# The first loads of an attention and FFN kernel on one queue, the first remainders shared otherwise, six early matmuls for nine

## What was changed

K's eight chunks stay first on SP's queue, and x tile 0, the identity, x tile 1 and the mask now follow them there; ScalarE issues no load any more. GpSimd makes the first remainders of units 4 and 6, and VectorE those of the six others, all of them ahead of the statistics of x tile 0. `WAKE` goes from nine matmuls to six.

```diff
--- before.py
+++ after.py
@@ -37,7 +37,7 @@
 SLOTS = NT + 2
 
 EARLY = 5
-WAKE = 9
+WAKE = 6
 
 
 BY_DMA = NT * B - 2
@@ -49,7 +49,7 @@
 
 
 UNITS = [[], [], [], [], [0, 1], [2, 3], [4, 5], [6, 7]]
-FIRST_POOL_UNITS = (4,)
+FIRST_POOL_UNITS = (4, 6)
 DVE_UNITS = (1, 3, 5, 7)
 FIRST_FREE = {5: 1, 6: 2, 7: 3}
 NU = 2 * NC
@@ -354,7 +354,11 @@
                 load_kt(0, n)
             for n in range(NC, NU):
                 load_kt(0, n)
-            for j in range(1, 5):
+            load_x(0, 0)
+            sp.dma_start(ident[:], ident_in).then_inc(ident_in_sem, 16)
+            load_x(0, 1)
+            sp.dma_start(mask[:], mask_in).then_inc(mask_in_sem, 16)
+            for j in range(2, 5):
                 load_x(0, j)
             sp.dma_start(had[:], had_in).then_inc(had_in_sem, 16)
             for k in range(NC):
@@ -753,9 +757,6 @@
                     round_q(b, NT - 1)
                     item(b + 1, 4)
 
-            act.dma_start(x_raw[:, 0:1, :], x_rows[:, 0:1, :]).then_inc(x_in_sem[0], 16)
-            act.dma_start(mask[:], mask_in).then_inc(mask_in_sem, 16)
-            act.dma_start(ident[:], ident_in).then_inc(ident_in_sem, 16)
             for n in range(NU):
                 split_kt(0, n)
             act.wait_ge(ident_in_sem, 16)
@@ -995,13 +996,11 @@
                     nc.vector.tensor_tensor(y[:, i % 4, :], ffn_bank(b, i)[:], z[:, (NT * b + i) % RING, :], ALU.add).then_inc(last_y_done, 1)
 
             nc.vector.memset(w_tern[:, 0, :], 1.0).then_inc(wake_set, 1)
-            for n in range(NC):
-                split_kt(0, n)
+            for n in range(NU):
+                if n not in FIRST_POOL_UNITS:
+                    split_kt(0, n)
             statistics(0, 0)
             mean_variance(0, 0)
-            for n in range(NC, NU):
-                if n not in FIRST_POOL_UNITS:
-                    split_kt(0, n)
             dve.wait_ge(ident_in_sem, 16)
             statistics(0, 1)
             mean_variance(0, 1)
```

## The computation

```python
def layernorm(x):                       # over the last axis, eps = 1e-5
    return (x - mean(x)) / sqrt(var(x) + eps)

def xattn(Q, K):                        # Q: layernorm of x, K: ctx_1024
    scores = einsum('btd,bsd->bts', K, K)
    scores = scores * tril(ones)        # no softmax
    return Q + einsum('bts,bsd->btd', scores, Q)

def ffn(x, weight):
    xh = x @ hadamard(512)
    xq = quantize_rows_4bit(xh)         # scale = max|xh| / 7 of each row
    wq = ternary_rows(weight)           # -s, 0 or s, s = mean|w| of each row
    return einsum('bsi,oi->bso', xq, wq)

x = x + xattn(layernorm(x), ctx_1024)
x = x + ffn(layernorm(x), L0_ffn_weight)
```

## Baseline

| | |
|---|---|
| time, median of 3 runs | 278.16 us (277.8 to 278.19) |
| the profiled execution | 277.41 us, span of its records 275.6 us |
| TensorE matmul (PE) busy | 266.5 us, 97% of the span |
| VectorE (DVE) busy | 205.0 us, 74% |
| ScalarE (ACT) busy | 182.8 us, 66% |
| GpSimd (POOL) busy | 157.7 us, 57% |
| granted TensorE clock, mean | 1.000 |
| chain of waits, share of TensorE | 85% |

### Profiler output for the unedited kernel

The page is one execution under the profiler, slowest core; times in us unless marked ns, Lnnn a source line. Parts: engine busy times, 40 slices in busy tenths (PEclk is TensorE's granted clock), DMA queues, the critical chain, the costliest instruction groups (busy, mean ns, idle before and its releaser), DMA issues.

```text
span 275.6 us, 4580 instructions
## 1 busy us (share of the span) xinstructions
PE 266.5 (97%) x1425; PEld 208.8 (76%) x1425; DVE 205.0 (74%) x427; ACT 182.8 (66%) x324; POOL 157.7 (57%) x317
## 2 busy tenths in 40 slices
PE   7999999999999999999999999999999999999982
PEld 3988897677777887677788888767777788777741
DVE  2888989796876778696887767778687677765484
ACT  3669789767458458967646458877745845976650
POOL 0566992966875353496683563287587535341065
PEclk9999999999999999999999999999999999999999
DMA  7990779346535964456862990655853323336434
GB/s 220 368 384 10 210 151 158 73 117 197 139 87 161 218 216 98 96 133 149 125 148 73 278 280 19 109 114 143 190 125 87 90 46 76 58 59 131 80 106 179
DMA packets 66024, 39.30 MB, mean 143 GB/s; under 512 B 52816, under 2 KB 53200, under 8 KB 66000
## 3 DMA queue, kind: packets, MB, share of 16 engines
q1 hardware_dynamic: 65424, 38.35, 56.0%
q10 hardware_dynamic: 576, 0.66, 0.8%
HBM read 18.02 MB, written 8.39 MB: 96 GB/s over the span
## 4 chain that ended last, share of the span: by engine, by line
PE 85%; DMA 3%; issue 3%; ACT 2%; DVE 2%; POOL 2%; POOLq 0%; SPq 0%; ACTq 0%
PE ps_item L388 32%; PE ps_att L428 31%; PE ps_had L452 9%; PE ps_ffn L474 8%; POOL y L1068 2%; DMA ut<-uh 2%; DMA qt<-q 2%; PE ps_had L388 2%; PE ps_ffn L396 1%; PE ps_item L404 1%; ACT v L622 1%; PE ps_item L411 1%; PE ps_item L409 1%; DVE x_lo L815 1%; ACT x_hi L589 1%
## 5 line engine op out<-in xcount | busy, mean ns | idle before, releaser
L428 PE MATMUL ps_att<-x_hi,a_hi 128*128 128x512 f32 x144 | 58.5, 407 | 0.0
L428 PE MATMUL ps_att<-x_hi,a_lo 128*128 128x512 f32 x144 | 57.8, 401 | 0.0
L428 PE MATMUL ps_att<-x_lo,a_hi 128*128 128x512 f32 x144 | 56.8, 395 | 0.0
L1060 POOL TENSOR_SCALAR z_var<-z_sq 128x1 f32<-128x1 f32 x32 | 6.4, 201 | 87.7 <-ACT junk L601 87.4
L585 ACT ACTIVATE a_hi<-ps_item,rstd 128x512 fp32r<-128x512 f32 (+3 forms) x46 | 26.2, 577 | 39.4 <-DVE ps_item L793 31.7
L1068 POOL TENSOR_TENSOR y<-y,z 128x512 f32<-128x512 f32 x31 | 42.4, 1371 | 2.1 <-DVE y L856 2.1
L388 PE MATMUL ps_item<-kt_hi 128*128 128x512 f32 (+3 forms) x172 | 40.7, 358 | 0.0
L388 PE MATMUL ps_item<-kt_hi,kt_lo 128*128 128x512 f32 (+3 forms) x172 | 37.6, 340 | 0.0
L388 PE MATMUL ps_item<-kt_lo,kt_hi 128*128 128x512 f32 (+3 forms) x172 | 37.5, 340 | 0.0
L800 DVE SCALAR_TENSOR_TENSOR a_lo<-ps_item,rstd,a_hi 128x512 fp32r<-128x512 f32 (+3 forms) x46 | 27.8, 609 | 9.7 <-ACT a_hi L585 9.3
L452 PE MATMUL ps_had<-had_h,ut 128*128 128x256 f16 x256 | 33.5, 274 | 1.3 <-ACT ut L614 0.7
(11 more groups left out here) (82 smaller groups left out, 470.3 us busy)
## 6 DMA issues: line engine op xcount, KB each, us to landing
kt_raw<-ctx_dram SPq DMA_DIRECT2D x32, 256.0 KB, 5.3
x_raw<-x_dram SPq DMA_DIRECT2D x31, 256.0 KB, 3.3
out_dram<-y SPq DMA_DIRECT2D x31, 256.0 KB, 3.1
w_raw<-weight_dram SPq DMA_DIRECT2D x4, 256.0 KB, 7.2
ut<-uh SPq DMA_TRANSPOSE x31, 3.9
qt<-q SPq DMA_TRANSPOSE x30, 2.5
x_raw<-x_dram ACTq DMA_DIRECT2D x1, 256.0 KB, 4.1
out_dram<-y ACTq DMA_DIRECT2D x1, 256.0 KB, 2.1
```

What stands on the lines that cost most here:

```text
L428: last = nc.tensor.matmul(ps_att[i % 2][:], l[:, at:at + P], r[:, j, :], start=(n == 0), stop=(n == 3 * i + 2))
L1060: nc.gpsimd.tensor_scalar(z_var[:, at], z_sq[:, at], 1.0 / (D * LIFT * LIFT), EPS / (LIFT * LIFT), ALU.mult, ALU.add).then_inc(z_var_done, 1)
```

## Measured

The edit cost 0.75% of the run time.

The changed kernel took 280.01 us, median of 20 executions (278.15 to 282.57), against 277.89 us (276.73 to 279.54) for the kernel before: a ratio of 1.0075, 95% interval 1.0054 to 1.0095. It is slower by about 2.1 us, where 277.8 us was forecast.

The account below looks back on a forecast made before the run. TensorE was taken to bound the start, then the first attention at 16.57 us, its mask moving sooner too. TensorE's 0.33 us passes to the end: 278.16 - 0.33 = 277.8 us, range 277.1 to 279.2.

Parts of the forecast that it names:

- The mask some 0.5 us sooner: Chain to the first attention: the first item's mask, ended at 16.32 us before, was to end some 0.5 us sooner.
- ScalarE's last four roundings should end about 1 us sooner: Start of the kernel: ScalarE's last four roundings, held 0.64 us by K, were to end about 1 us sooner.
- The gain of TensorE: First scores: start some 0.65 us earlier, at half speed, worth about 0.33 us, kept to the end.
- K's first chunk was forecast 0.5 to 0.7 us sooner: Start: K's first chunk, no longer sharing transfer time with x tile 0, was to land 0.5 to 0.7 us sooner.
- its old moment: First scores: TensorE's rise from 1.2 to 2.4 GHz was assumed at the same moment as before, giving 0.33 us.
- The other side named: Start: pause after six wake matmuls delays the rise to 2.4 GHz; 279.1 us; chance 0.24 of slower by over 0.2%.
- a rise 2.5 us later: Start: rise to 2.4 GHz delayed some 2.5 us by the pause, half of the work lost, 1.25 us.

## Looking back

### Why the prediction missed

The forecast was 277.8 us, range 277.1 to 279.2; the kernel took 280.01, slower by 2.1 us (ratio 1.0075). The main cause is the chain that leads to the first item's mask: statistics of x tile 0, norm, diagonal, split, mask. From the last rounding of K to that mask it took 4.98 us before and 6.67 us after, and the first attention waits for it.

- "The mask some 0.5 us sooner" is the step that failed. It ended at 17.98 us instead of 16.32. The prediction saw that x's statistics now stood behind the remainders, and still gave this no price; nor did it price GpSimd's second remainder. Four kernels with x tile 0 back on ScalarE's queue and six early matmuls give the prices: late statistics make the chain 1.02 us longer (4.93 to 5.95), GpSimd's second remainder 0.62 (to 5.55), both 1.77 (to 6.70). The ratios go the same way, 1.0009 with neither, 1.0047, 1.0046, and 1.0087 with both, though in the traces of the middle two TensorE, at half speed, came behind the mask. Early statistics had cost VectorE next to nothing before, as they stood at 8.72 us in a pause between K's chunks.
- How the second remainder costs: VectorE's last two remainders took 1.19 and 1.54 us beside GpSimd's, where undisturbed ones take 0.69; with one remainder on GpSimd and the statistics late, VectorE's last three took 2.12 us together. The Trainium skill, "SBUF — State Buffer", section "Who interferes with whom", states that a VectorE instruction with two inputs in SBUF contends with a GpSimd instruction that reads SBUF. The trace agrees, at 1.19 and 1.54 us against 0.69. With the statistics early it costs in another way: GpSimd began the norm at 12.36 us, right after its second remainder, and not at 10.74.
- "ScalarE's last four roundings should end about 1 us sooner" was mis-sized. In the two traces compared they ended at 11.31 us and before at 11.34: K's first chunk was there 1.31 us sooner, its last no sooner. That pair is the extreme one. In the three traces with every load on SP's queue the roundings ended at 10.59 to 11.31 us (mean 10.93), in the five with x tile 0, mask and identity on ScalarE's at 11.34 to 12.37 (mean 11.66): 0.7 us sooner in the mean, less than the 1.7 us by which the chain behind grew.
- The gain of TensorE was mis-sized: forecast 0.33 us, measured 1.02 (first attention reached at 15.55 instead of 16.57). K's first chunk was forecast 0.5 to 0.7 us sooner and came 1.31 sooner, so there was no pause after six matmuls. Nor did the rise to 2.4 GHz stay at its old moment: the first chunk's fourth matmul took 0.56 us at 5.20 and the fifth 0.40 at 5.60, where before the fourth, at 6.45, took 0.40 already. The whole gain went into the 2.54 us wait.
- The other side named was a clock that rises late because of a pause after six matmuls. It wasn't that here: the changed kernel has no such pause, and its second chunk's scores took 0.70 us; six early matmuls alone, where there was a pause, measured 1.0009 (0.9985 to 1.0034). It is real, though: in two kernels with x tile 0 back on ScalarE's queue and a pause of 0.8 to 0.9 us the second chunk's scores still took 1.16 us. Its price, a rise 2.5 us later, came from no row; in these two traces the rise came near 10.9 us, over 4 us later than before.
- Not named at all was a clock that falls later. After the 2.54 us wait the granted clock went to 0.50, and 36 score matmuls took 9.18 us instead of 7.54. Of the 18 executions behind the ratio, 7 have a mean clock at or below 0.994 (median 280.6 us, the others 279.13). With ten unused matmuls in the wait none of ten did, and the kernel took 279.17 us. That the wait brings the fall rests on these counts; the fall itself stands in one trace.

Added up: the others' 279.13 is 1.2 us above the kernel before. The first attention began 1.52 us late in the trace; with K's last rounding 0.7 us sooner in the mean and the chain 1.7 longer, it is about 1.0 us in a middling execution (an estimate from the traces above). The executions with a low mean clock, about four in ten, take some 1.5 us more.

### What to carry to other kernels

When one engine is busy all the time and another chain must meet it with next to no slack (here the mask ended 0.25 us ahead of the attention that needs it), price that chain, and not only the engine: an operation that moves from a pause of VectorE to behind its queue lengthens the chain that needs it, here by 1.0 us. Loads that come early help the engine that takes the first of them; a chain that hangs on the last one gains only what the last one gains. And a wait of some 2.5 us on TensorE may cost more than itself, by half-speed work behind it, as one trace here shows.

### What the runs showed of the hardware

With every load on SP's queue the bytes came at other times than with x tile 0, mask and identity on ScalarE's. Stretch from 3 to 7 us, before and then after (stretch; busy us and count of PE, PEld, DVE, ACT, POOL; granted clock; DMA share; GB/s):

```profile
3.00:7.00 4.00, 4.00 (x12) 2.04 (x11) 1.20 (x2) 1.92 (x4) 0.00 (x0) 1.00 1.00 335
```

```profile
3.00:7.00 4.00, 4.00 (x16) 2.83 (x15) 1.87 (x3) 1.85 (x3) 0.00 (x0) 1.00 0.81 247
```

In this stretch one queue gave 247, 255 and 258 GB/s in the three kernels that used it, two queues 306 to 343 in the five with ScalarE's. In the first 3 us it was the other way round, 118 to 127 against 59 to 84, and over the first 11 us the two come near each other, 257 to 263 against 262 to 275. The Trainium skill, "DMA: Bandwidth & Descriptors", section "Issuing engines are not separate DMA queues", states that starting transfers on several engines only saves the time it takes to start them; the first 11 us come near to that, the stretch from 3 to 7 us taken alone does not. Why the stretches differ was not tested.

The rise to 2.4 GHz came at different moments for one sequence. With a pause of 0.74 to 0.88 us behind the six early matmuls, the second chunk's scores ran at 2.4 GHz in two profiles (0.69 us) and at 1.2 GHz in two others (1.16 us), where the rise came near 10.9 us. The granted clock reads 1.00 in all of these early stretches; the matmuls' durations show the level. What decides between the two is open.
